# FFN 2: the bias add moved to GpSimd, products issued ahead of the next turns, and the first query of attention 3 split around two groups

## What was changed

TensorE takes group g - 1's product ahead of group g's turn. GpSimd adds the bias to `x_sb`, group by group, as soon as the last maximum is there, and VectorE's residual is one instruction that waits for this add. The first query of attention 3 is cut in three on VectorE: its statistics ahead of group 1's residual, its normalisation behind it, its residue behind group 2's residual, so that group 3's quantisation stands between the last two. The second query comes behind all four groups on VectorE, ScalarE and TensorE.

```diff
 # TensorE
                 for g in range(B // GROUP):
+                    if g:
+                        products(g - 1)
                     pe.wait_ge(f["xn"], g + 1)
                     wait(pe, f["yT"], g - 1)
                     for j in range(GROUP):
                         last = tr(bank_bf[g % 2][:, j * P:(j + 1) * P], yq8[:, g, j * D:(j + 1) * D], ident_bf[:, :])
                     last.then_inc(f["yT_ps"], 1)
-                    if g:
-                        products(g - 1)
-                    if 0 <= g - 2 < EARLY:
-                        early(g - 2, g - 2, 0)
+                    if g == 2:
+                        early(0, 0, 0)
                 products(B // GROUP - 1)
+                for t in range(1, EARLY):
+                    early(t, t, 0)
 # ScalarE
                     activation(yt8[:, g, :], bank_bf[g % 2][:, 0:GROUP * T], ACT.Copy).then_inc(f["yT"], 1)
-                    if 0 <= g - 2 < EARLY:
-                        early(g - 2, g - 2, 0)
+                    if g == 2:
+                        early(0, 0, 0)
+                for t in range(1, EARLY):
+                    early(t, t, 0)
 # GpSimd
+                pool.wait_ge(prep["stats"], 3)
+                for g in range(B // GROUP):
+                    seqs = slice(g * GROUP, (g + 1) * GROUP)
+                    tt(x_sb[:, seqs, :], x_sb[:, seqs, :], bias_rows[:, BF2:BF2 + 1, :].to_broadcast([P, GROUP, D]),
+                       ALU.add).then_inc(S[2]["xb"], 1)
                 for t in range(EARLY):
                     early(t, t, 0)
 # VectorE, the step of attention 3
                     else:
-                        xn_ready()
-                        statistics_ahead()
-                        q_rest()
-                        out()
+                        if part in (None, "input"):
+                            xn_ready()
+                        if part is None:
+                            statistics_ahead()
+                        if part in (None, "rest"):
+                            q_rest()
+                            out()
 # VectorE, FFN 2
                 def residuals(g):
                     x = x_sb[:, seqs(g), :]
+                    dve.wait_ge(S[2]["xb"], B + g + 1)
                     dve.wait_ge(f["o_ps"], g + 1)
-                    stt(flat(x), bank[6 + g % 2][:, :], w_scale[:, 11:12], flat(x), ALU.mult, ALU.add)
-                    drain()
-                    tt(x, x, bias_rows[:, BF2:BF2 + 1, :].to_broadcast([P, GROUP, D]), ALU.add).then_inc(x_done, GROUP)
+                    stt(flat(x), bank[6 + g % 2][:, :], w_scale[:, 11:12], flat(x), ALU.mult, ALU.add
+                        ).then_inc(x_done, GROUP)
...
                     if g + 1 < groups:
                         quantized(g + 1)
+                    if g == 1:
+                        early(0, 0, 0, "statistics")
                     residuals(g)
-                    if 0 <= g - 1 < EARLY:
-                        early(g - 1, g - 1, 0)
+                    if g == 1:
+                        early(0, 0, 0, "input")
+                    if g == 2:
+                        early(0, 0, 0, "rest")
+                for t in range(1, EARLY):
+                    early(t, t, 0)
```

## The computation

```python
def fake_quant_fp8(t):
    amax = jnp.max(jnp.abs(t))
    scale = FP8_E4M3_MAX / jnp.maximum(amax, 1e-12)
    q = (t * scale).astype(jnp.float8_e4m3fn).astype(jnp.float32)
    return q / scale
def _L2_ffn_ref(x, weight, bias):
    xq = fake_quant_fp8(x)
    wq = fake_quant_fp8(weight)
    return jnp.einsum('bsd,od->bso', xq, wq) + bias
...
x = x + _L2_ffn_ref(_layernorm(x, axis=-1), L2_ffn_weight, L2_ffn_bias)
x = x + _L3_xattn_ref(_layernorm(x, axis=-1), ctx_1024, ...)   # weights = 1 + tanh(scores), 8 heads of 16
x = x + _L3_ffn_ref(_layernorm(x, axis=-1), ...)
```

## The kernel as it stood

| | |
|---|---|
| median of 3 runs | 798.98 us |
| the profiled execution's own time | 796.89 us |
| its span | 795.1 us |
| busy: PE (TensorE) | 542.9 us, 68% |
| busy: DVE (VectorE) | 479.2 us, 60% |
| busy: ACT (ScalarE) | 433.5 us, 55% |
| busy: POOL (GpSimd) | 301.9 us, 38% |
| mean granted TensorE clock | 0.792 of full speed |

### Its profile

How to read it: one execution, slowest core, us unless ns; L and a number is a source line. 1 busy time by engine, 2 the same in 40 slices (tenths; PEclk the granted TensorE clock), 3 DMA queues, 4 the chain that set the end, 5 groups by cost and what they waited for, 6 DMA issues and landing times.

```text
span 795.1 us, 18435 instructions
## 1 busy us (share of the span) xinstructions
PE 542.9 (68%) x5619; PEld 361.5 (45%) x5619; DVE 479.2 (60%) x1400; ACT 433.5 (55%) x1045; POOL 301.9 (38%) x551
## 2 busy tenths in 40 slices
PE   5899999869997788883332224999994148872442
PEld 4577777655565555552010112556552135651231
DVE  2678777606443477674877763566766743326763
ACT  2767777644432366565576646455552024445774
POOL 2344544434654134322344356343412034324410
PEclk9999999968997589895555555798998558896556
DMA  8733333300001243430000001333320024550001
GB/s 226 217 76 76 71 67 79 75 1 1 0 11 30 62 99 91 107 82 10 1 0 0 0 1 49 89 95 78 89 71 11 0 70 126 143 129 0 0 2 53
DMA packets 102631, 47.54 MB, mean 60 GB/s; under 512 B 82160, under 2 KB 92080, under 8 KB 102448
## 3 DMA queue, kind: packets, MB, share of 16 engines
q1 hardware_dynamic: 102576, 46.87, 23.7%
HBM read 26.92 MB, written 19.92 MB: 59 GB/s over the span
## 4 chain that ended last, share of the span: by engine, by line
PE 30%; issue 26%; DVE 13%; POOL 9%; ACT 7%; DMA 5%; DVEq 4%; POOLq 3%; SPq 2%; ACTq 1%
PE bank L524 3%; PE bank L458 3%; PE bank L827 3%; DMA scratch_q<-q_parts 2%; DMA stacks<-scratch_q 2%; PE bank L473 2%; PE bank L565 2%; PE bank L800 2%; PE bank L802 2%; POOL tmp_a L1372 2%; DVE mx L1788 2%; PE bank L604 2%; PE bank L490 1%; DVE small L1598 1%; DVE xn L1764 1%
## 5 line engine op out<-in xcount | busy, mean ns | idle before, releaser
L963 ACT ACTIVATE probs<-bank 128x512 f32<-128x512 f32 x160 | 90.9, 595 | 51.8 <-PE bank L494 47.1
L1788 DVE TENSOR_REDUCE mx<-bank 128x4 f32<-128x512 f32 x160 | 103.9, 684 | 20.2 <-PE bank L473 19.5
L1405 POOL CAST q_parts<-resid 128x128 bf16<-128x128 f32 x48 | 14.3, 298 | 96.5 <-DVE resid L1804 96.3
L524 PE MATMUL bank<-probs,v_slot 128*9 128x128 f32 x1024 | 46.6, 304 | 2.6 <-ACT probs L963 0.6
L560 PE MATMUL bank<-w_ident,xn 128*128 128x128 f32 x64 | 21.6, 337 | 32.9 <-DVE xn L1764 16.2
L1804 DVE SCALAR_TENSOR_TENSOR resid<-bank,w_bias_cols,q_parts 128x128 f32<-128x128 f32 x48 | 16.8, 350 | 43.3 <-ACT q_parts L1013 43.2
L490 PE MATMUL bank<-stacks 48*128 48x128 bf16 x512 | 40.4, 231 | 2.8 <-DVE shift_t L1825 2.6
L494 PE MATMUL bank<-shift_t,pick_bf 64*128 64x128 bf16 x512 | 40.2, 230 | 0.0
L722 PE MATMUL bank<-wgu_q,yq_t 128*128 128x512 bf16 x16 | 9.9, 622 | 42.7 <-DVE v L1968 39.9
L1036 ACT ACTIVATE att<-bank 128x512 f32<-128x512 f32 (+1 forms) x48 | 25.1, 523 | 23.1 <-PE bank L524 21.0
L1344 POOL TENSOR_TENSOR stats<-stats,half_neg 128x1 f32<-128x1 f32 x32 | 17.5, 548 | 47.3 <-DVE stats L1759 47.1
(11 more groups left out here) (305 smaller groups left out, 1716.2 us busy)
## 6 DMA issues: line engine op xcount, KB each, us to landing
stacks<-scratch_k SPq DMA_DIRECT2D x64, 96.0 KB, 2.2
stacks<-scratch_q SPq DMA_DIRECT2D x64, 96.0 KB, 2.2
scratch_k<-k_parts SPq DMA_DIRECT2D x48, 96.0 KB, 1.8
scratch_q<-q_parts SPq DMA_DIRECT2D x48, 96.0 KB, 2.0
scratch_k<-k_parts SPq DMA_DIRECT2D x48, 64.0 KB, 1.7
scratch_q<-q_parts SPq DMA_DIRECT2D x48, 64.0 KB, 1.7
stacks<-scratch_k SPq DMA_DIRECT2D x16, 192.0 KB, 2.6
stacks<-scratch_q SPq DMA_DIRECT2D x16, 192.0 KB, 2.5
```

What stands on the lines that cost most here:

```text
L524: last = mm(bank[4][32 * j:32 * j + w, cols], v, probs[:, (s * U + u) % 4, j * T:(j + 1) * T], start=layer < 3, stop=True, skip_group_chec ...
L963: activation(probs[:, slot, :], bank[2 + u % 2][:, :], ACT.Tanh if layer == 3 else ACT.Exp, scale=float(d) ** -0.5).then_inc(sm["p"], 1)
L1788: top_ = reduce(mx[:, sM, at * UNIT:(at + 1) * UNIT], bank[u % 2][:, :].rearrange("p (h k) -> p h k", h=UNIT), AX.X, ALU.max)
```

## Measured

Faster: a run takes 0.52% less time than it did.

The time after is 791.49 us, the median of 20 runs (784.51 to 795.51); the kernel before, run beside it, had 794.66 us (788.97 to 800.6, 20 runs). The ratio after to before is 0.9948, 95% interval 0.9926 to 0.9971, so the change saves 0.5%: 0.0052 x 794.66 = 4.1 us, between 2.3 and 5.9 us (the two medians lie 3.2 us apart). The profiled execution took 789.82 us with a span of 788.0 us and a mean granted clock of 0.793.

The account below looks back on a forecast made before the run. VectorE's queue with its waits sets attention 3's start: 3.4 + 3.2 + 2.3 = 8.9 us off, against a 0.6 us wait and some 0.7 us, about 7.5 us; 7 kept, so 792.0 us from 798.98, range 787.0 to 797.5.

Parts of the forecast that it names:

- The start of the third query's normalisation in attention 3: On VectorE, at 649.33 us before: should start about 7.5 us earlier.
- The products ahead of the turns: FFN 2, residuals of groups 0 to 2 on VectorE: three waits for TensorE's product go, 3.4 us in all.
- The first query's waits hidden: Attention 3, query 0 on VectorE: waits of 0.74 and 1.59 us fall under group 1's residual and group 3's quantisation, 2.3 us.
- The first query's own residue: Attention 3, query 0: moves only by about 1.6 us, so its stack lands about when the scores want it.
- I expect GpSimd to yield: FFN 2 quantisation: GpSimd's four adds yield to VectorE, which loses four bias adds from its queue, 3.2 us.
- The new wait of group 3's residual: FFN 2 on VectorE: this residual comes soon behind its quantisation and waits for its product, estimated at 0.6 us.
- The further 0.7 us: VectorE's queue: some 0.7 us may go to queueing and to VectorE's turns with GpSimd.
- its three savings, 8.9 us: VectorE's queue: product waits 3.4 us, bias adds 3.2 us and query 0's two waits 2.3 us come off.
- What reaches the end: From attention 3 to the kernel's end: 7 us kept of the 7.5 us by which the third query's normalisation starts earlier.
- The fall to 804 us: Attention 3: stacks not landed and the clock low for longer give back all and cost 5 us more, 804 us.

## Afterwards

### Why the prediction was right in its direction and too large in its gain

The prediction was 792.0 us, 7 us less than before. The measured median is 791.49 us, but the kernel before measured 794.66 us beside it and not 798.98, and the saving by the ratio is 4.1 us (2.3 to 5.9). That the two times lie 0.5 us apart is luck: the saving was forecast too large, from a starting level that was 4.3 us too high. The start of the third query's normalisation in attention 3, forecast 7.5 us earlier, is luck in the same way: in the two profiled executions it moved from 649.33 to 641.63 us, 7.70 us, but 2.06 us of that had come about before VectorE's last maximum of FFN 2 (618.30 and 616.24 us), where both kernels have the same code. The change itself gave the other 5.64 us.

- **Main cause.** In FFN 2 and the start of attention 3, the gain comes from the order of the work and not from moving the bias add. The stretch between VectorE's last maximum in FFN 2 and the third query of attention 3 fell from 31.03 to 25.39 us, 5.64 us. Taking each group's product on TensorE ahead of the next group's turn (its transposes), alone, gave 3.65 us. The rest of the new order (the first query cut around the fourth group's quantisation, the second behind all groups), as the difference between two kernels, gave 2.28 us more. Moving the bias to GpSimd on top of both cost 0.29 us. The three steps lead from one kernel to the next, so they add up to the 5.64 us. With the new order and the bias left on VectorE the whole kernel took 0.9875 of the time before (0.9795 to 0.9955); with the bias move alone no change was seen (0.9997, 0.9946 to 1.0047).

- **The products ahead of the turns: right.** The prediction took away three waits of VectorE for the product, 3.4 us. Measured alone: 3.65 us, and the three waits were gone.

- **The first query's waits hidden: right.** It took off 2.3 us (0.74 for GpSimd's power instruction in the statistics, 1.59 for ScalarE's copy of the query). Measured, as the difference between two of the kernels: 2.28 us, in which a new wait of 0.30 us, of group 3's residual for its product, is already taken off, so 2.58 us for the step. The first query's own residue, which was to come about 1.6 us earlier, came 20.41 us after the last maximum instead of 20.53 us: the slow quantisation, next point, took that gain (with GpSimd's adds left out, 18.00 us).

- **"I expect GpSimd to yield": this step failed.** The prediction had VectorE gain 3.2 us by the bias move at no cost, because a GpSimd copy had stretched to 0.79 us while VectorE's add kept its 0.69. There VectorE's add had started first, at 648.73 us, the copy at 648.78. The same trace had a sign of the other order: the first query's normalisation, at 636.20 us, took 0.44 us where GpSimd's fill of a tile was already running, and the third query's, at 649.33, took 0.34. Both lines of the kernel before, VectorE's add and GpSimd's fill:

```profile
648.73 0.69 DVE L2155 TENSOR_TENSOR x_sb<-x_sb,w_bias_rows 128x512 f32<-128x512 f32 x1
```

```profile
636.03 0.53 POOL L1382 MEMSET k_parts<- 128x512 f32 x1
```

  In the changed kernel the adds are released by the last maximum and run from 616.48 us on, so they are already running when VectorE comes with its first tensor_scalar at 618.15 us. Now VectorE waits: three instructions took 1.09, 1.33 and 1.33 us instead of 0.49, 0.43 and 0.43. With the adds left out they were short again and the stretch 2.41 us shorter. With the adds cut into sixteen of 0.45 us or more, they took 0.72, 0.52 and 0.52 us: each lost 0.1 to 0.2 us, less than one short add, where the long adds had cost each of them 0.6 to 0.9 us. So in this case the one that had begun first was held up less: GpSimd's copy, begun 0.05 us behind VectorE's add, took 0.79 us instead of 0.29, and the tensor_scalars, begun behind GpSimd's adds, took 1.09 to 1.33 us instead of 0.43 to 0.49, while those adds took at most 1.44 us instead of 1.26. With the adds in sixteen pieces VectorE's tensor_tensors were slower too, 0.78 instead of 0.69 us.

- **The new wait of group 3's residual: mis-sized.** It was estimated at 0.6 us and measured 1.18 us. With the bias adds still on VectorE, one of them ahead of this residual, it was 0.30 us. So even without the collision 0.88 us of the bias move would have gone into this wait. The four adds with their drains held some 3.1 us of VectorE's queue in the new order, and 3.1 - 2.41 - 0.88 leaves nothing. The further 0.7 us that the prediction set aside for queueing was not needed: its three savings, 8.9 us, less 1.18 and 2.41 give 5.3 us, near the measured 5.64.

- **What reaches the end.** The prediction took nearly all of the local gain through to the end (7 of 7.5 us). The measured 4.1 us (2.3 to 5.9) allows all of the 5.64 us and also less than half; whether some of it is given back isn't settled. In the two profiled executions the part from the third query's normalisation to the end took 145.8 us before and 146.4 us after. Attention 3 itself, from that start to the last query's residue, took 55.56 us before and 57.17 after, and in all seven profiled kernels (these two and the five variants) between 55.56 and 58.12 us, the longest with the new order and the bias on VectorE. The first 20 us of it, before, after and in that longest one, in columns us, the busy time of TensorE, its weight loads, VectorE, ScalarE and GpSimd, granted clock, DMA share, GB/s:

```profile
649.30:669.30 20.00, 16.66 (x143) 11.50 (x143) 7.21 (x30) 8.86 (x22) 7.05 (x19) 0.69 0.49 125
```

```profile
641.60:661.60 20.00, 16.82 (x135) 11.68 (x139) 6.52 (x28) 8.71 (x21) 7.46 (x20) 0.63 0.54 144
```

```profile
641.30:661.30 20.00, 16.66 (x114) 11.49 (x114) 6.48 (x27) 7.83 (x20) 7.43 (x20) 0.52 0.51 137
```

  The granted clock of these 20 us is 0.69, 0.63 and 0.52, so of these three executions those in which attention 3 took longer had the lower clock: read in steps of 0.5 us it was 0.50 at first and rose to 1.00 some 12, 15 and 19 us into the 20. That is the way in which the prediction feared a loss, in a smaller size. With one profiled execution of each kernel it isn't shown that the change causes it: the kernel with the shortest stretch, the adds left out, had 0.67 and 56.13 us. The twenty times of the changed kernel alone spread over 11 us. The fall to 804 us, by stacks that had not landed, did not come: ScalarE's first instruction on the scores of attention 3 followed the third query's normalisation by 2.51 us before and 2.49 us after, and TensorE's waits for stacks in attention 3 were 2.2 us before and 2.4 us after.

### What to carry to other kernels

Before work is moved to GpSimd to relieve VectorE, look at what VectorE runs while GpSimd is at it, and who comes first: here GpSimd adds of 1.26 to 1.44 us, already running, held up each VectorE tensor_scalar that met them by 0.6 to 0.9 us (2.4 us lost of 3.1 us moved). Cutting them into short pieces gave 1.44 us back. Placing them beside other work was not tried; with the adds left out altogether the stretch was 2.12 us shorter than with them on VectorE, and that is the most such a place could bring here. Where one engine's wait recurs in each turn of a loop, see first whether the releasing engine's queue has independent work ahead of the wanted one: here a swap of two statements on TensorE gave 3.65 us of the 5.64. When run-to-run spread is as large as the effect, measure the stretch between two fixed instructions, and the total only to see that nothing large is given back.

### What the runs showed of the hardware that was not expected

VectorE's three tensor_scalars of 128x512 (the second on uint32, the others on fp32) went from 0.49, 0.43 and 0.43 to 1.09, 1.33 and 1.33 us when GpSimd's SBUF adds of 1.26 to 1.44 us each were already running, and each of the three slow ones ended 0.3 us behind the end of an add. What one instruction of VectorE loses went with the length of GpSimd's instructions and not with the bytes: cut into sixteen short adds, 0.45 us long before VectorE's first tensor_scalar, the same work gave VectorE back 1.44 of the 2.41 us. It took GpSimd 9.52 us instead of 5.29, of which some 2 us are the short adds' own length.
